# DLRM tower with a compressed interaction network: four-way sums done by one strided reduction or by two halving additions

### Which function is being tuned?

```python
h = x = e                                  # (2048, 39, 16)
for i in range(3):                         # S = 128
    out = relu(einsum('bfd,bgd,fgs->bsd', x, h, W[i]) + b[i])
    if i != 2: h, direct = out[:, :64], out[:, 64:]
    else:      direct = out
    outs.append(direct)
z = sum(concatenate(outs, axis=1), axis=-1)     # (2048, 256): the sum over d
h = relu(concatenate([z, dense_ctx], axis=1) @ W_top1 + b_top1)
y = relu(h @ W_top2 + b_top2) @ W_top3
```

### What does the change do?

The helpers `sum_block` and `sum_tile`, each one `tensor_reduce` over the middle one of three axes, are replaced by `fold`: an addition of the upper half of the 512 columns to the lower half, in place, and then an addition of the two halves of the remaining 256 columns into the output. The second addition waits for the first by a semaphore, of which there is one for each of the four places. The number of sums stays: one of `direct01` and one of `direct2` per block, one of `part01` and one of `part2` per tile.

```diff
-            def sum_block(direct, part, slot):
-                return nc.vector.tensor_reduce(
-                    part[:, slot, :], direct.rearrange("p (d b) -> p b d", d=DB), AX.X, ALU.add)
-
-            def sum_tile(part, z):
-                return nc.vector.tensor_reduce(z[:, :], part[:, :, :].rearrange("p j b -> p b j"), AX.X, ALU.add)
+            def fold(four, out, halved, before):
+
+                nc.vector.tensor_tensor(four[:, 0:2 * P], four[:, 0:2 * P], four[:, 2 * P:4 * P],
+                                        ALU.add).then_inc(halved, 1)
+                dve.wait_ge(halved, before + 1)
+                return nc.vector.tensor_tensor(out, four[:, 0:P], four[:, P:2 * P], ALU.add)
+
+            def flat(part):
+                return part[:, :, :].rearrange("p j b -> p (j b)")
...
-                sum_block(direct01[:, r % 2, :], part01, r % BPT).then_inc(reduced, 1)
+                fold(direct01[:, r % 2, :], part01[:, r % BPT, :], halved01, m).then_inc(reduced, 1)
...
-                    sum_tile(part01, z01).then_inc(z01_ready, 1)
+                    fold(flat(part01), z01[:, :], halved_z01, t).then_inc(z01_ready, 1)
...
-                sum_block(direct2[:, :], part2, r % BPT).then_inc(parts2, 1)
+                fold(direct2[:, :], part2[:, r % BPT, :], halved2, m).then_inc(parts2, 1)
...
-                    sum_tile(part2, z2).then_inc(z2_ready, 1)
+                    fold(flat(part2), z2[:, :], halved_z2, t).then_inc(z2_ready, 1)
```

More of the change, by code:

```diff
@@ L249, in build @@
         hidden_ready = [sem(f"hidden_ready{layer}") for layer in (1, 2)]
+        halved01 = sem("halved01")
+        halved2 = sem("halved2")
+        halved_z01 = sem("halved_z01")
+        halved_z2 = sem("halved_z2")
         reduced = sem("reduced")
```

### What does the profiler show before the change?

The page is one execution under the profiler, slowest core; times in us unless marked ns, Lnnn a source line. Parts: engine busy times, 40 slices in busy tenths (PEclk is TensorE's granted clock), DMA queues, the critical chain, the costliest instruction groups (busy, mean ns, idle before and its releaser), DMA issues.

```text
span 2591.0 us, 32288 instructions
## 1 busy us (share of the span) xinstructions
PE 2445.0 (94%) x8140; PEld 1505.2 (58%) x8140; DVE 2257.7 (87%) x2481; ACT 1760.4 (68%) x2410; POOL 1972.5 (76%) x1206
## 2 busy tenths in 40 slices
PE   1699999999999999999999999999999999999999
PEld 0355565656656565666666565666656556666643
DVE  1679999999989999999999998999999899999961
ACT  1567777767767776777777676767767676777731
POOL 6778788787878878787887878788887778855630
PEclk9799999999999999999999999999999999999999
DMA  2544453444445344444544453444445344444400
GB/s 66 136 115 123 113 140 107 126 118 129 110 112 139 107 129 115 129 110 124 128 116 123 113 139 102 125 123 122 117 117 135 102 126 122 121 119 119 117 35 0
DMA packets 194463, 296.02 MB, mean 114 GB/s; under 512 B 41251, under 2 KB 55843, under 8 KB 194286
## 3 DMA queue, kind: packets, MB, share of 16 engines
q1 hardware_dynamic: 174454, 290.48, 40.4%
q0 software_dynamic: 19968, 5.15, 2.2%
q10 hardware_dynamic: 8, 0.01, 0.0%
HBM read 285.65 MB, written 9.84 MB: 114 GB/s over the span
## 4 chain that ended last, share of the span: by engine, by line
POOL 57%; issue 21%; DVE 7%; PE 7%; ACT 6%; DMA 1%; POOLq 0%; SPq 0%; ACTq 0%; DVEq 0%
POOL p_lo L458 36%; POOL emb L447 21%; DVE prod L774 4%; PE acc L924 4%; ACT p_hi L564 3%; ACT hid L534 2%; PE acc L981 1%; DVE d_lo L785 1%; DVE stage L780 1%; PE hid L972 1%; PE hid L970 1%; DVE prod L754 1%; PE hid L971 1%; DVE part L792 0%; ACT direct L547 0%
## 5 line engine op out<-in xcount | busy, mean ns | idle before, releaser
L458 POOL TENSOR_TENSOR p_lo<-prod,p_hi 128x1024 fp32r<-128x1024 f32 x576 | 1372.9, 2391 | 365.8 <-ACT p_hi L564 360.9
L774 DVE TENSOR_TENSOR prod<-hid,x_copy 128x1024 f32<-128x1024 f32 x1024 | 1225.8, 1212 | 112.3 <-POOL p_lo L458 95.5
L924 PE MATMUL acc<-prod,w_sb 128*128 128x512 f32 (+1 forms) x2688 | 1229.7, 593 | 1.2 <-ACT direct L547 1.1
L564 ACT ACTIVATE p_hi<-prod 128x1024 fp32r<-128x1024 f32 x576 | 608.1, 1056 | 253.9 <-DVE prod L774 243.6
L924 PEld LDWEIGHTS acc<-prod,w_sb 128*128 128x128 f32 (+1 forms) x2688 | 504.3, 190 | 465.3 <-issue 426.7
L534 ACT ACTIVATE hid<-acc,b_sb 32x512 f32<-32x512 f32 x1024 | 659.7, 644 | 130.8 <-DVE prod L774 110.0
L447 POOL DMA_INDIRECT emb<-tbl_in,ids_tile x624 | 598.9, 960 | 157.1 <-issue 125.8
L924 PE MATMUL acc<-p_hi,w_hi 128*128 128x512 f32 x1152 | 555.8, 482 | 19.5 <-ACT direct L547 11.2
L572 ACT ACTIVATE d_hi<-stage 128x512 fp32r<-128x512 f32 x512 | 306.0, 598 | 289.7 <-DVE stage L780 283.1
L924 PE MATMUL acc<-p_hi,w_lo 128*128 128x512 f32 x1152 | 452.4, 393 | 0.0
L924 PE MATMUL acc<-p_lo,w_hi 128*128 128x512 f32 x1152 | 366.2, 399 | 62.6 <-POOL p_lo L458 62.2
(11 more groups left out here) (41 smaller groups left out, 666.2 us busy)
## 6 DMA issues: line engine op xcount, KB each, us to landing
x_copy<-x_scratch SPq DMA_DIRECT2D x1280, 128.0 KB, 2.9
x_shift<-x_scratch SPq DMA_DIRECT2D x441, 234.0 KB
emb<-tbl_in,ids_tile POOLq DMA_INDIRECT x624
x_scratch<-x_t SPq DMA_DIRECT2D x64, 78.0 KB
x_scratch<-x_t SPq DMA_DIRECT2D x64, 40.0 KB
z_scratch<-z SPq DMA_DIRECT2D x32, 64.0 KB
x_copy<-w_split_in SPq DMA_DIRECT2D x1, 1664.0 KB
x_copy<-z_scratch SPq DMA_DIRECT2D x2, 768.0 KB, 5.3
```

What stands on the lines that cost most here:

```text
L458: nc.gpsimd.tensor_tensor(p_lo[:, at, :, :], prod[:, pos, :, :], p_hi[:, at, :, :].bitcast(F32), ALU.subtract).then_inc(lo_ready, 1)
L564: nc.scalar.activation(p_hi[:, index % P_RING, :, :], prod[:, pos, :, :], ACT.Copy).then_inc(hi_ready, 1)
L774: nc.vector.tensor_tensor(prod[:, slot, :, :], left.unsqueeze(1).to_broadcast([P, PAIR, COLS]), x_copy[:, r % XC, pair * PAIR:(pair + 1) * ...
L924: return nc.tensor.matmul(bank, w, rhs, start=first, stop=last)
```

### How long did it take before?

| what | value |
|---|---|
| time, median of 3 runs | 2592.85 us (2591.85 to 2593.41) |
| time of the profiled execution | 2593.17 us |
| its span | 2591.0 us |
| busy PE | 2445.0 us (94%) |
| busy DVE | 2257.7 us (87%) |
| busy POOL | 1972.5 us (76%) |
| busy ACT | 1760.4 us (68%) |
| busy DVE, 738 to 1954 us | 1137.1 of 1216 us |
| busy PE, 738 to 1954 us | 1186.0 of 1216 us |
| granted PE clock, 738 to 1954 us | 1.00 |

### What was expected?

DVE was taken to set the pace; 78 sums on the path times 0.34 us saved 27 us, less a few us for blocks with many gathers, giving 2568 us, 8 times in 10 between 2548 and 2585 us.

### Faster or slower?

Change in run time: +7.4%.

The kernel with the halving additions takes 2784.03 us (median of 4 runs, 2783.15 to 2784.45) against 2593.13 us for the kernel before in the same comparison: ratio 1.0737, 95% interval 1.0718 to 1.0755. It is slower by 191 us. The profiled execution took 2783.15 us, its span is 2781.1 us, and the granted PE clock is 1.00 from 130 to 1954 us, as before.

The account below looks back on a forecast made before the run.

Parts of the forecast that it names:

- DVE sets the pace and PE has a little slack: Steady part: DVE is busy 94% of it, idling only for short waits; PE waits for p_lo sometimes and never holds DVE.
- A pair of additions costs about 0.65 us, the reduction 0.99 us: At each of the 160 sums: the pair replaces the reduction and saves about 0.34 us of DVE, together 54 us.
- The sums of layer 2 stand beside the chain, so their saving turns into a wait: Layer 2: a shorter sum only lengthens DVE's wait for POOL, 0.43 us in a block without the z2 sum.
- the chain: From layer 1's last product through ACT (hid, direct, p_hi) and POOL (p_lo) to the product of slot 5 of layer 2.
- The sums of layers 0 and 1 stand on the path: 78 x 0.34 us: Ahead of layer 2's wait for POOL: 64 block and 16 tile sums, less a few at the ends, save 27 us.
- The way to end slower: a late second addition, and both disturbing POOL; 2609 us: At 78 sums: the dependent pair costs 1.2 us instead of 0.65, 0.2 us more per sum; chance of slower 0.04.

### Why was the prediction wrong?

The prediction was 2568 us, and the kernel takes 2784 us. The main cause is a stall of DVE by POOL: an addition with both inputs in SBUF does not run while POOL subtracts, and the block sum of layers 0 and 1 stands on two of POOL's subtractions. There the pair takes 3.77 us instead of the 0.97 us that the reduction took. Sixty-two such blocks make 62 x 2.80 = 174 us. The tile sum of layer 2 meets another subtraction. With only the block sum of layers 0 and 1 put back to a reduction, the block with that tile sum took 38.02 us against 36.61 us before, 1.4 us longer, in 15 tiles about 21 us (in one of the 15 the block sum of layer 2 meets the subtraction instead); the tile sum of layers 0 and 1, which runs free right behind a stalled pair, gives back 0.34 us in each, about 5 us. Together this is about 190 us, where 191 were measured; the other five stalls of layer 2's block sums, in the first and last blocks, are not counted in it. That the second input in SBUF is what matters was shown by changing it alone: with the second input read from PSUM, the same pair in the same place took 0.70 us in all 62 blocks while POOL subtracted.

Point by point:

- *DVE sets the pace and PE has a little slack.* On PE nothing spoke against it: two kernels that only changed what DVE spends on its sums, or where it spends it, came 26 and 52 us under before, so PE's slack was at least that. On DVE it held only in part. In two blocks of four, DVE waits 1.47 us at slot 5 of layer 1, where it waits 0.4 us in the others: POOL first issues five gathers in a row, from 1099.49 to 1105.44 us in one such block, and begins its subtraction right behind them, at 1105.46 us. Such a block takes 37.64 us, where one with fewer gathers takes 36.61 us although it holds the `z2` sum as well. And with only the block sum of layers 0 and 1 moved, reductions kept, DVE was busy for 2253.4 us instead of 2257.7 us, yet the kernel was 52 us faster: the gain came from waits.
- *A pair of additions costs about 0.65 us, the reduction 0.99 us.* This is the step that failed. The size was worked out from products and from `d_lo`, and both read one of their inputs from PSUM. Where nothing collides the size was right (0.66 us measured for the layer-2 sum). But no row with two inputs in SBUF, beside a POOL subtraction, stood behind it, and in the place that counts it was short by 3.1 us. With this the sign of the whole forecast went.
- *The sums of layer 2 stand beside the chain, so their saving turns into a wait.* This held. With the layer-2 pair 0.31 us shorter and no tile sum in the block, the block still took 37.63 us, as before, and DVE's next wait, for ACT's `d_hi`, grew from 0.47 to 0.79 us. With all sums shortened, the wait for POOL that had been missing behind the `z2` sum was there as well, 0.42 us.
- *The sums of layers 0 and 1 stand on the path: 78 x 0.34 us.* This held too. With all stalls removed by second inputs in PSUM (whose sums then hold other values), the kernel took 2566.2 us, 2 us from the forecast and 26 us under before, where 27 us had been counted.
- *The way to end slower: a late second addition, and both disturbing POOL; 2609 us.* The direction was right and the mechanism turned round. POOL's subtractions kept their mean (2391 ns before, 2394 ns after), and DVE was the one held. The price was taken as 0.2 us per sum, where it was 2.8 us.

The trace before held a warning. POOL subtracted from 1067.83 to 1072.52 us and again from 1072.70 us, and the reduction ran from 1071.37 to 1072.43 us on top of it. The replacement had to run in that place, with another kind of operand. The Trainium skill, "SBUF — State Buffer", section "Who interferes with whom", states that a DVE instruction with two inputs in SBUF contends with a GpSimd instruction that reads SBUF, and that a `tensor_reduce` never contends on this chip; its section "Summary: rules for kernel authors" states that of the two the second one to issue fully blocks until the first finishes. This case's traces agree: 2.39 us for an addition that takes 0.29 us alone, with an end 0.15 us behind that of the subtraction, and 1.06 us for the reduction beside one. Where the addition started 0.05 to 0.07 us ahead of POOL, in 56 blocks, it took 0.29 us, and the subtraction took 2.47 us against 2.40 us, so there POOL lost a little.

That the sum is now two instructions made it worse. The first addition waits for the subtraction under way, and by then ACT has rounded the next slot, so POOL begins its next subtraction 0.13 us before the second addition is issued. One sum so pays for parts of two subtractions: 1.43 and 2.39 us. What the semaphore between the two adds to this was not tried.

### What carries over to other kernels?

Before an instruction of DVE is replaced, look at how many of its tensor inputs lie in SBUF and at what POOL does in that place. A size read from rows with an input in PSUM holds for two inputs in SBUF only where POOL is not already subtracting; a slower reduction with one input can be the faster choice. Where such an addition is wanted, its place decides: with the block sum of layers 0 and 1 behind slot 5 of layer 1 the kernel took 2784 us, and with the same instructions behind slot 1, where POOL does not yet subtract, 2553 us. A shorter operation is worth its saving only on the path, and moving the block sum into a wait brought 52 us, twice the 26 us that shortening all four brought with no stall in the way.

### What did the runs show of the hardware?

- A stalled DVE instruction is shown as busy, not as idle: the mean of one group rises to 1407 ns, DVE's busy time from 2257.7 to 2436.2 us, and no wait names POOL for it. The sign is two groups of one shape with different means, or one group whose durations fall in two clumps (0.29 and 2.4 us).
- The order of the two starts decides, within 0.1 us. In the changed kernel the second addition of the layer-2 block sum took 0.29 us in the 56 blocks where it started 0.05 to 0.07 us ahead of POOL's subtraction, and 2.49 to 2.51 us in five where it started 0.02 us behind. With the block sum moved, 58 additions that started 0.06 us or more ahead of POOL ran free, and one that started 0.23 us ahead was held all the same, for 2.76 us; why, is open.
- POOL's gathers did not hold such additions: 0.43 us with a gather issued at the same moment, as without. In the kernel with the block sum moved, 178 additions overlapped gathers alone, and none took over 0.1 us more than in the other places.
- A strided reduction of 512 columns to 128 took 1.06 us, where an addition of 512 columns takes 0.68 us. With nothing in its way the pair of additions does cost a third less, 0.66 us against 0.97 us.
